# Four transformer blocks on one core: how the softmax sums of the narrow heads reach their rows

### Which function is being tuned?

```python
def _attend(q, k, v):                     # L3; 16 heads, HD = 8
    sim = jnp.einsum('bhid,bhjd->bhij', q, k) * HD ** (-0.5)
    attn = jax.nn.softmax(sim, axis=-1)
    out = jnp.einsum('bhij,bhjd->bhid', attn, v)
    return out.transpose(0, 2, 1, 3).reshape(out.shape[0], -1, D)
```

### Which lines change?

For a pair, VectorE reads the value bank and moves each head's sum to that head's rows (stream_shuffle: within each 32 rows, row i takes row SUM_ROWS[i]) into the reciprocal's buffer. ScalarE then takes Ln and Exp there, and VectorE multiplies the value bank by the result into the output buffer. The ones of the values now fill 8 columns in place of one. The bank is held until the last product. The matrix dsel2, its eight loads and its zeroing are gone; waits on the constants' loads count 12 in place of 20.

```diff
+SUM_ROWS = [16 * (i // 16) + 8 + i % 8 for i in range(32)]
...
     elif narrow_second:
-        m = pl.turn("heads_out", OUT_SLOTS)
-        copy = pl.add("gather", "act", tend - 3, 494, [G.valued, pl.out_free[m]], G=G)
-        copy.frees, copy.slot, copy.hold = [G.holder], m, pl.out_free[m]
-        G.gather, G.m = copy, m
-        G.norm = pl.add("norm", "pe", tend - 3, 858, [copy], banks=1, G=G)
+        G.norm = None
+        G.spread = pl.add("spread", "dve", tend - 3, 640, [G.valued, pl.recip_free], G=G)
+        G.spread.hold = pl.recip_free
         finish(pl, G, tend, L)
...
-    G.log = pl.add("log", "act", tend - 3, 494, [G.norm, pl.recip_free], G=G)
-    G.log.frees, G.log.hold = [G.norm], pl.recip_free
+    G.log = pl.add("log", "act", tend - 3, 494 if a.wide else 536,
+                   [G.norm, pl.recip_free] if a.wide else [G.spread], G=G)
+    G.log.frees, G.log.hold = [G.norm] if a.wide else [], pl.recip_free
     G.recip = pl.add("recip", "act", tend - 3, 536, [G.log], G=G)
-    if a.wide:
-        m = pl.turn("heads_out", OUT_SLOTS)
-        G.m = m
-        G.heads = pl.add("heads", "dve", tend - 3, 1137, [G.recip, G.valued, pl.out_free[m]], G=G)
-        G.heads.frees, G.heads.hold = [G.holder], pl.out_free[m]
-    else:
-        G.heads = pl.add("heads8", "pool", tend - 3, 1306, [G.recip], G=G)
+    m = pl.turn("heads_out", OUT_SLOTS)
+    G.m = m
+    G.heads = pl.add("heads", "dve", tend - 3, 1137 if a.wide else 610, [G.recip, G.valued, pl.out_free[m]], G=G)
+    G.heads.frees, G.heads.hold = [G.holder], pl.out_free[m]
...
-                        else:
-                            if fresh("pe", G.gather):
-                                pe.wait_ge(*done(G.gather))
-                            last = nc.tensor.matmul(bank(st), dsel2[:], heads_out[:, G.m, 0, :], start=True, stop=True)
...
-                        last = nc.scalar.activation(heads_out[:, G.m, 0, :], bank(G.holder), ACT.Identity)
...
-                        last = nc.scalar.activation(recip[:], bank(G.norm), ACT.Ln)
+                        last = nc.scalar.activation(recip[:], bank(G.norm) if a.wide else recip[:], ACT.Ln)
...
+                        else:
+                            last = nc.vector.tensor_tensor(heads_out[:, G.m, 0, :], bank(G.holder), recip[:], ALU.mult)
+                    elif kind == "spread":
...
+                        last = nc.vector.stream_shuffle(recip[:], bank(G.holder), SUM_ROWS)
...
-                    elif kind == "heads8":
...
-                        last = nc.gpsimd.tensor_tensor(heads_out[:, G.m, 0, :], heads_out[:, G.m, 0, :], recip[:],
-                                                       ALU.mult)
...
-                        nc.gpsimd.memset(v[:, :, 0, :, 8], 1.0)
-                        last = nc.gpsimd.memset(v[:, :, 1, :, 24], 1.0)
+                        nc.gpsimd.memset(v[:, :, 0, :, 8:16], 1.0)
+                        last = nc.gpsimd.memset(v[:, :, 1, :, 24:32], 1.0)
```

More of the change, by code:

```diff
@@ L104, in __init__ @@
         self.par = n % 2
-        self.maxima, self.scored, self.probs = [], [], {}
+        self.maxima, self.scored, self.probs, self.heads = [], [], {}, None
 class Step:
@@ L521, in heads_before @@
     if G.a.wide:
-        chain = [X for X in pl.groups[:G.n] if X.norm is not None]
+        chain = [X for X in pl.groups[:G.n] if X.heads is not None]
         return chain[-back].heads if len(chain) >= back else None
-    chain = [X for X in pl.groups[:G.n] if X.norm is not None]
+    chain = [X for X in pl.groups[:G.n] if X.heads is not None]
     if len(chain) < back:
@@ L842, in build @@
         flat = sb("flat", [P, 2, P])
-        center, center8, ident32, dsel2 = (sb(n, [P, P]) for n in ("center", "center8", "ident32", "dsel2"))
+        center, center8, ident32 = (sb(n, [P, P]) for n in ("center", "center8", "ident32"))
         ident, one_mask = sb("ident", [P, P], BF16), sb("one_mask", [P, 2, P], BF16)
@@ L971, in _ @@
                 sp.dma_start(cond_w, cond_w_in).then_inc(const_loaded, 16)
-                sp.wait_ge(zeroed, 2)
+                sp.wait_ge(zeroed, 1)
                 sp.dma_start(ctx_all[0:DC, 0, :], ctx_in).then_inc(const_loaded, 16)
@@ L976, in _ @@
                 sp.dma_start(fold_w["L3s"], kept_src("L3s_wo")).then_inc(const_loaded, 16)
[L977 to L982, removed]
                 sp.dma_start(rope_table[:].rearrange("p k c -> p (k c)"),
@@ L1005, in _ @@
                              kept_in[:, KEPT_AT["L1w1"][0]:KEPT_AT["L1w1"][0] + 3 * FF]).then_inc(sems["l1w"], 16)
-                sp.wait_ge(const_loaded, 20 * 16)
+                sp.wait_ge(const_loaded, 12 * 16)
             @block.gpsimd
             def _(pool):
-                nc.gpsimd.memset(dsel2[:], 0.0).then_inc(zeroed, 1)
                 nc.gpsimd.memset(averages, 1.0 / DC).then_inc(setup_pool, 1)
@@ L1031, in _ @@
                 nc.vector.tensor_tensor(silu[:], silu[:], cond[:], ALU.mult).then_inc(setup_vector, 1)
-                dve.wait_ge(const_loaded, 20 * 16)
+                dve.wait_ge(const_loaded, 12 * 16)
                 nc.vector.tensor_copy(ident32[:], ident[:]).then_inc(setup_vector, 1)
@@ L1075, in _ @@
                 load_exp_ln()
-                act.wait_ge(const_loaded, 20 * 16)
+                act.wait_ge(const_loaded, 12 * 16)
                 nc.scalar.activation(silu[:], cond[:], ACT.Exp, scale=-1.0).then_inc(setup_scalar, 1)
@@ L1095, in _ @@
             def _(pe):
-                pe.wait_ge(const_loaded, 20 * 16)
+                pe.wait_ge(const_loaded, 12 * 16)
                 pe.wait_ge(setup_vector, 3)
@@ L1326, in _ @@
                     elif kind == "norm":
[L1327 to L1334, removed]
-                        else:
-                            if fresh("pe", G.gather):
-                                pe.wait_ge(*done(G.gather))
-                            last = nc.tensor.matmul(bank(st), dsel2[:], heads_out[:, G.m, 0, :], start=True, stop=True)
+                        for p in range(2):
+                            if a.tiles > 1 and fresh("pe", G.tallies[p, a.tiles - 1]):
+                                pe.wait_ge(*done(G.tallies[p, a.tiles - 1]))
+                        for i in range(4):
+                            last = nc.tensor.matmul(banks[32 * i:32 * i + 32, st.bank, :], ones[0:a.nk, 0:32],
+                                                    probs[0:a.nk, G.probs[i // 2, 0].slot, i % 2, :],
+                                                    start=True, stop=True)
                     elif kind == "out":
@@ L1480, in _ @@
                                                     scale=a.scale)
-                    elif kind == "gather":
-                        if fresh("act", G.valued):
-                            act.wait_ge(*done(G.valued))
+                    elif kind == "log":
+                        sums = G.norm if a.wide else G.spread
+                        if fresh("act", sums):
+                            act.wait_ge(*done(sums))
                         if fresh("act", st.hold):
                             act.wait_ge(*done(st.hold))
-                        last = nc.scalar.activation(heads_out[:, G.m, 0, :], bank(G.holder), ACT.Identity)
[L1487 to L1491, removed]
-                        last = nc.scalar.activation(recip[:], bank(G.norm), ACT.Ln)
+                        last = nc.scalar.activation(recip[:], bank(G.norm) if a.wide else recip[:], ACT.Ln)
                     elif kind == "recip":
@@ L1614, in _ @@
                             dve.wait_ge(*done(st.hold))
-                        last = nc.vector.tensor_tensor(heads_out[:, G.m, :, :], unit(G.holder),
-                                                       recip[:].unsqueeze(1).broadcast_to([P, 2, N]), ALU.mult)
+                        if a.wide:
+                            last = nc.vector.tensor_tensor(heads_out[:, G.m, :, :], unit(G.holder),
+                                                           recip[:].unsqueeze(1).broadcast_to([P, 2, N]), ALU.mult)
+                        else:
+                            last = nc.vector.tensor_tensor(heads_out[:, G.m, 0, :], bank(G.holder), recip[:], ALU.mult)
+                    elif kind == "spread":
+                        if fresh("dve", G.valued):
+                            dve.wait_ge(*done(G.valued))
+                        if fresh("dve", st.hold):
+                            dve.wait_ge(*done(st.hold))
+                        last = nc.vector.stream_shuffle(recip[:], bank(G.holder), SUM_ROWS)
                     elif kind == "gate_bias":
@@ L1669, in _ @@
                         last = nc.gpsimd.tensor_tensor(so_far, so_far, probs[:, G.probs[st.p, st.t].slot, :, :], ALU.add)
-                    elif kind == "heads8":
-                        if fresh("pool", G.recip):
-                            pool.wait_ge(*done(G.recip))
-                        last = nc.gpsimd.tensor_tensor(heads_out[:, G.m, 0, :], heads_out[:, G.m, 0, :], recip[:],
```

(1 more changed line is left out.)

### What does the profiler show before the change?

The page is one execution under the profiler, slowest core; times in us unless marked ns, Lnnn a source line. Parts: engine busy times, 40 slices in busy tenths (PEclk is TensorE's granted clock), DMA queues, the critical chain, the costliest instruction groups (busy, mean ns, idle before and its releaser), DMA issues.

```text
span 2305.3 us, 34646 instructions
## 1 busy us (share of the span) xinstructions
PE 2181.2 (95%) x14538; PEld 813.7 (35%) x14538; DVE 1348.5 (58%) x1715; ACT 1240.0 (54%) x1588; POOL 642.5 (28%) x364
## 2 busy tenths in 40 slices
PE   4999999999999999898999999999999999889897
PEld 3333333334444432222333333333344442222232
DVE  1866656654655567787555445444434446788762
ACT  1434434444455557677774444444455555677785
POOL 0455665556512100000002444444530000000010
PEclk9999999999999999899999999999999998999999
DMA  7000000000100020000000000000000000000000
GB/s 226 1 1 1 1 1 1 1 1 1 38 1 1 1 49 5 1 1 1 19 1 15 1 1 1 1 1 1 1 1 1 1 1 1 1 1 1 1 5 14
DMA packets 17291, 23.26 MB, mean 10 GB/s; under 512 B 8496, under 2 KB 14064, under 8 KB 16112
## 3 DMA queue, kind: packets, MB, share of 16 engines
q1 hardware_dynamic: 17136, 21.05, 3.2%
HBM read 20.00 MB, written 1.05 MB: 9 GB/s over the span
## 4 chain that ended last, share of the span: by engine, by line
PE 83%; DVE 7%; ACT 6%; issue 2%; POOL 0%; DVEq 0%; ACTq 0%; POOLq 0%
PE banks L1315 13%; PE banks L1292 12%; PE banks L1219 11%; PE banks L1274 10%; PE banks L1323 5%; PE banks L1345 5%; DVE neg_max L1579 4%; PE banks L1363 4%; ACT probs L1478 3%; PE banks L1230 3%; PE banks L1298 3%; PE banks L1332 3%; PE banks L1254 3%; PE banks L1370 2%; PE banks L1200 2%; PE banks L1205 2%
## 5 line engine op out<-in xcount | busy, mean ns | idle before, releaser
L1579 DVE TENSOR_REDUCE neg_max<-banks 128x2 f32<-128x1024 f32 (+1 forms) x640 | 712.3, 1135 | 368.4 <-PE banks L1274 366.4
L1478 ACT ACTIVATE probs<-banks 128x1024 f32<-128x1024 f32 (+1 forms) x640 | 641.9, 1024 | 413.8 <-PE banks L1298 327.1
L1669 POOL TENSOR_TENSOR probs<-probs 128x1024 f32<-128x1024 f32 x192 | 456.9, 2406 | 286.7 <-PE banks L1315 212.0
L1292 PE MATMUL banks<-qk 64*128 64x512 bf16 (+1 forms) x2048 | 304.7, 384 | 22.3 <-DVE neg_max L1579 10.4
L1274 PE MATMUL banks<-qk 64*128 64x512 bf16 (+1 forms) x2048 | 297.7, 382 | 26.1 <-DVE neg_max L1579 16.3
L1315 PE MATMUL banks<-probs,vs 128*32 128x512 f32 x2048 | 245.7, 597 | 0.3 <-ACT probs L1478 0.3
L1659 POOL TENSOR_TENSOR rope_buf<-rope_buf 128x512 f32<-128x512 f32 (+1 forms) x104 | 132.6, 1276 | 384.9 <-DVE rope_buf L1525 369.1
L1673 POOL TENSOR_TENSOR heads_out<-heads_out,recip 128x512 f32<-128x512 f32 x32 | 40.5, 1267 | 714.8 <-ACT recip L1496 714.8
L1292 PEld LDWEIGHTS banks<-qk 64*128 64x128 bf16 (+1 forms) x2048 | 86.7, 93 | 296.4 <-issue 112.7
L1219 PE MATMUL banks<-hs,wide_self 128*128 128x512 f32 x384 | 180.4, 604 | 2.1 <-ACT hs L1408 1.6
L1274 PEld LDWEIGHTS banks<-qk 64*128 64x128 bf16 (+1 forms) x2048 | 92.2, 94 | 240.5 <-issue 59.8
(11 more groups left out here) (154 smaller groups left out, 2479.8 us busy)
## 6 DMA issues: line engine op xcount, KB each, us to landing
wide_self<-self_in SPq DMA_DIRECT2D x2, 1536.0 KB, 7.6
wide_cross<-cross_in SPq DMA_DIRECT2D x2, 1536.0 KB, 9.7
region<-kept_in SPq DMA_DIRECT2D x3, 768.0 KB, 4.4
probs<-mod_w_in SPq DMA_DIRECT2D x1, 1600.0 KB, 6.3
xs<-x_in SPq DMA_DIRECT2D x4, 256.0 KB, 7.4
wide_self<-self_in SPq DMA_DIRECT2D x1, 1024.0 KB, 11.1
wide_self<-self_in SPq DMA_DIRECT2D x16, 64.0 KB, 8.6
wide_cross<-cross_in SPq DMA_DIRECT2D x1, 1024.0 KB, 13.8
```

The lines of the kernel that those rows point to most:

```text
L1292: last = nc.tensor.matmul(banks[0:nk, st.bank + j, :], k_side(G, st.p, kl)[rows, lo:lo + nk], q_side(G, st.p, ql)[rows, :], start=n == 0, ...
L1478: last = nc.scalar.activation(probs[0:a.nk, st.slot, :, :], banks[0:a.nk, st.fill.bank:st.fill.bank + 2, :], ACT.Exp, scale=a.scale)
L1579: last = nc.vector.tensor_reduce(to, src, AXIS_X, ALU.max, negate=True)
L1669: last = nc.gpsimd.tensor_tensor(so_far, so_far, probs[:, G.probs[st.p, st.t].slot, :, :], ALU.add)
```

### How long did it take before?

| | before |
|---|---|
| median of 3 runs | 2309.8 us (2295.9 to 2309.86) |
| profiled execution: its time, and its span | 2307.06 us, 2305.3 us |
| TensorE busy | 2181.2 us (95%) |
| VectorE busy | 1348.5 us (58%) |
| ScalarE busy | 1240.0 us (54%) |
| GpSimd busy | 642.5 us (28%) |
| GpSimd product of the narrow heads (L1673) | 32 times, 40.5 us |

### Faster or slower?

Run time went up by 1.7%.

The kernel got slower: 2345.0 us median (2340.6 to 2348.2, 4 runs) against 2306.2 us for the kernel before (4 runs of its own), a ratio of 1.0174 with a 95% interval of 1.0134 to 1.0214. The forecast was 2288 us.

The account below looks back on a forecast made before the run. TensorE was taken to bound the narrow layers, other engines close behind. Gains of 24 us (TensorE), 3 us (ScalarE) and 1 us (loads), less 7 us (VectorE), gave 21 us off 2309.8, about 2288 us; range 2270 to 2310.

Parts of the forecast that it names:

- TensorE bounds the narrow layers: Narrow layers: TensorE sets the time, busy 191.4 of 210 us and 88.2 of 100 us, other engines close behind.
- the product is on the chain: Chain of waits, 70 us piece: the removed TensorE product holds 3.1%, 2.2 us, which is two products.
- 0.7 x 35 us = 24 us: TensorE, 32 pairs: 1.1 us less each, 35 us, weighted 0.7 for its chain share, 24 us gained.
- VectorE loses 0.17 x 44 = 7 us: VectorE, 32 pairs: two added operations of 0.69 us each, 44 us, weighted 0.17 for its chain share.
- ScalarE gains 3 us: ScalarE, 32 pairs: a 0.60 us copy less each, 19 us, weighted 0.15 for its chain share.
- the new order moves several us either way: Whole kernel: the scheduler orders all work anew, which can move the time by several us either way.
- The eight loads at the start, 1 us: Kernel start: eight small loads go away, put at 1 us gained, a guess.
- The way to the other side: Narrow layers: VectorE finishes last, 44 us count fully against 24 us gained, about 2330 us; slower by over 1% 0.10.

### Why was the prediction wrong?

The main cause of the 39 us: the 0/1 product was TensorE work that cost the narrow layers no time, and VectorE, for whose row maxima TensorE waits, got 45 us more. So the removal gave nothing back. In the two narrow stretches 26 us of TensorE work went, 28 us came back as idle time and 35 us as slower matmuls, as TensorE's clock was granted more often at the lower of its two levels, half of full speed. 31 of the 39 us are there in a kernel that makes the same exchange and keeps the order of all other steps. In that order the two parts were also tried one by one (medians of whole kernels):

| in the old order | VectorE as before | VectorE's two operations added |
|---|---|---|
| 0/1 product kept | 2306 us | 2318.9 us |
| 0/1 product gone | 2314.5 us (operations there, but 32 of 512 columns) | 2337.1 us |

With VectorE's operations in, taking the product away costs 18 us, where a gain of 24 us was forecast; TensorE's waits in the narrow stretches then grow from 69 to 88 us, 11 us of it for row maxima and exponentials. VectorE's operations cost 13 us with the product there, and shortening them brings 23 us without it. Of the 31 us, 8 to 18 thus go with the product and 13 to 23 with VectorE's operations: by these medians the two together cost some 10 us more than one by one, and which is the larger share is not settled.

In the two narrow stretches, L1 and L3 together (TensorE's idle time is the length less its busy time; the loss at the lower clock is one less the granted clock, times the length, which takes TensorE as busy there and, with a clock of two figures, is good to some 3 us; work at full clock is the rest):

| kernel | length | idle | lost at the lower clock | work at full clock |
|---|---|---|---|---|
| before | 711 us | 66 | 28 | 617 |
| changed | 748 us | 94 | 63 | 591 |
| old order, product kept, VectorE's operations added | 721 us | 74 | 29 | 619 |
| old order, product gone, VectorE's operations added | 737 us | 92 | 55 | 590 |
| the same, VectorE's operations short | 715 us | 82 | 42 | 591 |

The points of the forecast:

- *TensorE bounds the narrow layers, the product is on the chain, and 0.7 x 35 us = 24 us are gained.* This step failed: the gain was nil, and with VectorE's operations in place the removal cost 18 us. The work did go, 26 us at full clock (617 to 591), but more than that came back. A place on the chain says that a step ended last there, not that the next engine has its result ready sooner when the step is gone: with nothing changed but the product cut to a single bf16 pass, the kernel took 2305.7 us against 2306.3, and of 14.5 us less work 10.5 came back as idle time. A TensorE busy for 91% (191 of 210 us) was read as the bound, where its slack lies in short waits that take up what is freed.
- *The clock* had no place in the sum, though it stood at 0.93 and 0.95 in two of the three stretches that were read. In the changed kernel TensorE was busy for 7.6 of the 10 us before one fall, with VectorE busy for 9.9, and then ran at half clock for 13.5 us. Over the whole span of the profiled executions the mean clock went from 0.982 to 0.967, so the time at the lower level from 2 x 0.018 x 2305 = 83 us to 2 x 0.033 x 2339 = 154 us; half of the 71 us more is 36 us. The Trainium skill, TensorE: Matmul & The Clock Gate, section on HAM oscillation, reckons the penalty in this way, as time at the lower clock times one less the ratio of the clocks. The traces agree: so reckoned, the work at full clock comes out at 617 and 619 us in the two kernels of the table with the product and at 590 to 591 us in the three without it, whatever their idle time and clock.
- *VectorE loses 0.17 x 44 = 7 us.* The size of the operations was right (0.73 and 0.68 us), the weight too small: they cost 12.8 us with the product kept (6.7 to 18.2 by its interval), and 23 us came back when they were shortened with the product gone.
- *ScalarE gains 3 us, the new order moves several us either way.* The changed kernel is 8 us above the one with the same shuffle and VectorE product in the old order, which still has ScalarE's copy. The copy, the longer-held bank and the new order are in these 8 us together; they were not parted. A kernel with the new work, the copy, a bank freed early and an order of its own took 2339.1 us, and the old work in another order 2298.6 us. So several us for an order is right, and a gain from ScalarE was not seen.
- *The eight loads at the start, 1 us.* A guess, and near: TensorE's first matmul began at 17.95 us in place of 18.75.
- *The way to the other side: VectorE becomes the last to finish and its 44 us count in full, 2330 us.* The right direction and 15 us short, but only part of the mechanism: the 24 us of gain set against the loss were not there, and with both operations cut to 32 columns the changed kernel still took 2334.9 us, 10 us less.

What stays open: that the idle time is what lowers the clock is read from the stretches before the falls and from the pair with and without the product; no run held the clock up and left all else as it was. The link is not strict. With the product shortened TensorE was idle for 77 us in the narrow stretches and lost 28 us at the lower clock, no more than before; with the output product done twice it was, in the fastest run of that kernel, idle for 94 us and lost 45 us, where the changed kernel with the same idle time lost 63. That time and clock go together is plainer: the four runs of that one kernel took from 2351 us at a clock of 0.975 to 2370 us at 0.965. Nor is it settled why shortening VectorE's operations brings 23 us in the old order and only 10 us in the new one: with short operations the missing copy, the longer-held bank and the new order are together worth 20 us in place of 8.

### What carries over to other kernels?

An engine that is 90% busy, with many short waits between its pieces, can be paced by its neighbours, as TensorE was here: before a step of it is counted as a gain, ask which wait takes up the freed time, and test it by shortening that step alone. TensorE work that fills such gaps can be free, and here the clock was higher with it (0.979 against 0.968); moving it to the engine for whose results TensorE waits (here VectorE's row maxima) lost twice. Read the granted clock of the stretch beside the busy share, and put the time at the lower level into the sum.

### What did the runs show of the hardware that was not expected?

The clock fell without any long pause: 7.6 us busy in 10 us, with no wait over 1.3 us, came before 13.5 us at half clock. TensorE work given back in a place that is waited for, the output product done twice, cost 18.5 us for 35 us of work, at clocks of 0.965 to 0.975 from run to run (the changed kernel: 0.963 to 0.967), while the 0/1 product in its old place saved 18 us. A shuffle of 128x512 float32 from a bank took 727 ns, 46 ns more than a product of the same size (681 ns).
